# Mixed graph tower on one core: the tail with seven buffers for gated halves, eight for halves that come back, earlier weights, and last columns as 112 and 16

## The chip, the cores and the metric

One core of one Trainium2 chip. The metric is device time in microseconds (us) of one execution; smaller is better. TensorE (PE) multiplies matrices, VectorE (DVE) and ScalarE (ACT) work on elements, GpSimd (POOL) issues indirect DMAs, SyncE (SP) issues the other DMAs.

## What is computed

```python
def reference(x, cls_tok, ...):
    h = tok(x)                                  # unfold 3x3, two gated projections, per image
    h = concatenate([cls_tok, h], axis=1)       # 16 images x 3137 rows of 64
    h = h + attn(layernorm(h))                  # linear oscillator scan along each image
    h = h + ffn(layernorm(h))
    return h

def ffn(x, ...):                                # 50192 nodes; the graph spans the first 16384
    h = (x_flat @ W_gat).reshape(M, 4, 4)       # heads x experts
    e = leaky_relu(a_src[src] + a_dst[dst])     # 262144 edges and one loop for each node
    alpha = softmax of e over the edges of one dst
    agg = segment_sum(h[src] * alpha, dst)
    scores = layernorm(agg).mean over heads     # one score for each of 4 experts
    w = softmax(top 2 of scores)
    out = sum over experts of g[expert] * (gelu(x @ W1[expert] + b1) @ W2[expert] + b2)
```

## The kernel before

All engines run their own queue in the written order and meet on semaphores. The kernel has three stages.

The front (not touched) turns the images into rows, sorts the edges by destination, and writes a table row of 24 values for each node.

The middle runs the four expert networks on all nodes, 512 nodes ("a half") at a time, two halves to a pair. For the 16384 graph nodes the gates are not known yet, so the 32 halves of four experts' outputs, 128 x 1024 values (512 KB) each, are parked in DRAM (`outputs_d`). Meanwhile POOL gathers, with one indirect DMA for each of 2048 edge columns (line 796), the source rows of the sorted edges, and DVE scans them in chunks, `scan(k)`. `SIZES` holds the chunks' columns: fifteen of 128, then 96 and 32. A chunk's scan starts when its gathers have landed, and ends by freeing `scan_used`. On that, SP stores the results to `partial` (line 557). After the store of chunk 15 SP also loads the nodes' own rows (`own`, line 657) into the ring buffer which chunk 15 used, and only then stores chunk 16, in the same queue.

The tail is where most of the change lies. After the last chunk DVE and PE carry segments that cross partitions (a chain of small operations, lines 1860 to 1900) while POOL waits for the last store and gathers `fix` (line 800), which DVE uses from line 1888 on; POOL writes the corrected rows back and then gathers the results of the 16384 nodes, 128 nodes by one indirect DMA (line 811), 128 of these in five node batches, `NODE_BATCHES`, of 24, 32, 32, 24 and 16 (that is 6, 8, 8, 6 and 4 halves; halves are numbered 0 to 31 below, batches 0 to 4).

For each batch DVE waits for the gathers (line 1924), takes three differences and signals `w_in`; ACT takes their exponential, the weights (line 1251); DVE goes on at line 1930 with the node sums and `gate_fn`, the gate's arithmetic (lines 1792 to 1822), in which ACT has two more parts: a logarithm and an exponential for the standard deviation (lines 1183 and 1185), and the exponential of the gates (1187). Then come the batch's halves. For each half DVE multiplies the parked outputs, which have come back into one of four buffers `yback`, by the gates into one of three buffers `yb` (line 1943, "the gating"). PE adds the four experts and the residual `hr` up in one of four PSUM banks (lines 1064 and 1065), ACT copies the sum out (line 1258), SP stores a pair (623), loads a later pair's residual (612), and loads parked halves (651), all of it in one order.

These waits tie the tail together:

```python
dve.wait_ge(yin[hidx % 4], 16 * (hidx // 4 + 1))     # the half is back
wait(dve, S["halves_summed"], hidx - 2)              # PE has read the buffer used three halves ago
wait(pe, S["halves_out"], hidx - 3)                  # ACT has emptied the bank used four halves ago
```

ACT's queue has, for each batch, the weights, `gate_fn` and then the batch's copies, so that the weights of batch n + 1 stand behind all copies of batch n.

Of the kernel before, what the change touches and what calls it, by code (L numbers as in the profile page):

```python
# [12 lines left out]
IMAGES, CH, SIDE = 16, 64, 56  # L13
# [11 lines left out]
HEADS, EXPERTS = 4, 4  # L25
# [8 lines left out]
P = 128  # L34
COLS = EDGES // P
# [55 lines left out]
    return out  # L91

SC = 128
SIZES = [SC] * (COLS // SC - 1) + [96, 32]
SCHUNKS = len(SIZES)
FROM = [sum(SIZES[:k]) for k in range(SCHUNKS)]
assert sum(SIZES) == COLS
# [9 lines left out]
FF = NT // P  # L107
# [5 lines left out]
GATE_BATCHES = [GRAPH_NODES, GRAPH_NODES + P * GK, NODES - P * GK]  # L113
NODE_BATCHES = [(0, 24), (24, 56), (56, 88), (88, 112), (112, 128)]
NB = 32

SORT_AT = 4
SEARCH_AT = 12
# [22 lines left out]
def wait(eng, sem, value):  # L141

    if value > 0:
        eng.wait_ge(sem, value)


def build(nc, x, cls_tok, tokW1, tokb1, tokW2, tokb2, tokW3, tokb3, A_diag, Bmat, Cmat, Dvec, dtv,
# [12 lines left out]
    with ctx:  # L160
# [168 lines left out]
        mcT = carve([P + 1])[0:VW, :]  # L329
        vcT = carve([P + 1])[0:VW, :]  # L330
        exT = carve([2, P])[0:VW, :, :]
        yback = [hh[n // 2][:, n % 2, :, :].rearrange("p e n -> p (e n)")[:, 0:FF * EXPERTS * CH] for n in range(4)]

        ps = ctx.enter_context(nc.psum_tensor("ps", [P, 8 * NT]))

        def bank(n, k=1):
# [10 lines left out]
            ends_ready endsT_done cin_ready exT_in exT_done cin_done fix_in fix_ex fix_exd fixed_ready fixed_st  # L347
            expert_in th_in g_sq g_std g_e g_ex gt_ready gt_st ffx0 ffx1 ff0 ff1 out0 out1 hid_done hh_done s_done yT_done
            y_done2 y_read y_copied yst0 yst1 yo_done rows_in nrow00 nrow01 nrow10 nrow11 node_used w_in w_ex
            yin0 yin1 yin2 yin3 yb_read  # L350
            halves_gated halves_summed halves_out""".split()
        S = {n: sem(n) for n in names}
        xin = [S[f"x{n}"] for n in range(SLOTS)]
# [9 lines left out]
        ost = [S["out0"], S["out1"]]  # L363
        yst = [S["yst0"], S["yst1"]]
        nrows = [[S["nrow00"], S["nrow01"]], [S["nrow10"], S["nrow11"]]]
        yin = [S[f"yin{n}"] for n in range(4)]

        WEIGHT_LOADS = 44
        FRONT_OVER = 4
# [63 lines left out]
        def _(sp):  # L433
# [214 lines left out]


            def load_y(hidx):  # L650
                d(yback[hidx % 4], outputs_d[hidx * P:(hidx + 1) * P, :]).then_inc(yin[hidx % 4], 16)

            for hidx in range(4):
                load_y(hidx)
            for k in range(max(SCAN_AFTER_PAIR.values()) + 1, SCHUNKS - 1):
                scan_moves(k)
# [5 lines left out]
            for m in range(GRAPH_PAIRS):  # L662
                for z in range(2):
                    hidx = 2 * m + z
                    if hidx + 4 < 2 * GRAPH_PAIRS:
                        sp.wait_ge(S["yb_read"], hidx + 1)
                        load_y(hidx + 4)
                if m:
                    store_out(OUT_PAIRS + m - 1)
                    if m + 1 < GRAPH_PAIRS:  # L670
                        load_h(OUT_PAIRS + m + 1)
# [144 lines left out]
        def _(pe):  # L816
# [239 lines left out]
            for hidx in range(2 * GRAPH_PAIRS):  # L1056
                k, z = OUT_PAIRS + hidx // 2, hidx % 2
                o = bank(1 + hidx % 4)[:, 0:FF * CH]
                pe.wait_ge(S["halves_gated"], hidx + 1)
                if z == 0:  # L1060
                    pe.wait_ge(ff[k % 2], 32 * (OUT_PAIRS // 2) + 16 * ((k - OUT_PAIRS) // 2 + 1))
                wait(pe, S["halves_out"], hidx - 3)
                for ee in range(EXPERTS):
                    mm(o, ident[:, :], yb[hidx % 3][:, :, ee, :], start=ee == 0, stop=False)  # L1064
                mm(o, ident[:, :], hr[k % 2][:, z, :, :], start=False, stop=True).then_inc(S["halves_summed"], 1)  # L1065


# [1 line left out]
        def _(act):  # L1069
# [111 lines left out]
            def gate_fn(n, K, g):  # L1181
                act.wait_ge(S["g_sq"], n + 1)
                a(r1[:, 0:K], r1[:, 0:K], ACT.Ln, scale=1.0 / HE, bias=eps_c[:, :])
                nc.scalar.drain()
                a(r1[:, 0:K], r1[:, 0:K], ACT.Exp, scale=-0.5).then_inc(S["g_std"], 1)
                act.wait_ge(S["g_e"], n + 1)
                a(g, g, ACT.Exp, scale=1.0 / HEADS).then_inc(S["g_ex"], 1)
# [58 lines left out]
            a(exT, exT, ACT.Exp).then_inc(S["exT_done"], 1)  # L1246
            act.wait_ge(S["fix_ex"], 1)
            a(fm[:, 0:2, :], fm[:, 0:2, :], ACT.Exp).then_inc(S["fix_exd"], 1)
            for n, (j0, j1) in enumerate(NODE_BATCHES):
                act.wait_ge(S["w_in"], n + 1)  # L1250
                a(sw[:, :, 0:j1 - j0, :], sw[:, :, 0:j1 - j0, :], ACT.Exp).then_inc(S["w_ex"], 1)
                gate_fn(len(GATE_BATCHES) + n, j1 - j0, g1[:, j0:j1, :])
                for hidx in range(j0 // FF, j1 // FF):
                    k, z = OUT_PAIRS + hidx // 2, hidx % 2
                    act.wait_ge(S["halves_summed"], hidx + 1)
                    if z == 0:
                        act.wait_ge(ost[k % 2], 16 * (k // 2))
                    a(yo[k % 2][:, z, :, :].rearrange("p j c -> p (j c)"), bank(1 + hidx % 4)[:, 0:FF * CH], ACT.Copy)\
                        .then_inc(S["halves_out"], 1)
# [3 lines left out]
        def _(dve):  # L1263
# [645 lines left out]
            for n, (k0, k1) in enumerate(NODE_BATCHES):  # L1909
# [27 lines left out]
                v.nop().then_inc(S["node_used"], 1)  # L1937
                gate_fn(len(GATE_BATCHES) + n, K, g1[:, ks_n, :])
                for hidx in range(k0 // FF, k1 // FF):
                    dve.wait_ge(yin[hidx % 4], 16 * (hidx // 4 + 1))  # L1940
                    wait(dve, S["halves_summed"], hidx - 2)
                    gates_z = g1[:, hidx * FF:(hidx + 1) * FF, :].rearrange("p j e -> p (j e)")
                    v.tensor_tensor(yb[hidx % 3].rearrange("p j e c -> p (j e) c"),  # L1943
                                    yback[hidx % 4].rearrange("p (n c) -> p n c", c=CH),
                                    gates_z.unsqueeze(2).broadcast_to([P, FF * EXPERTS, CH]), ALU.mult)
                    v.drain()
                    v.nop().then_inc(S["halves_gated"], 1)
                    v.nop().then_inc(S["yb_read"], 1)
# [42 lines left out]
```

## Time and profile before

| what | us |
|---|---|
| median of 3 runs | 3935.76 (3934.3 to 3937.07) |
| the profiled execution's own time | 3940.46 |
| its span, first to last instruction | 3938.5 |
| POOL busy | 2467.8 |
| DVE busy | 2236.6 |
| PE busy | 1959.2 |
| ACT busy | 1172.2 |

The span is what the trace covers; the own time is 1.96 us more and belongs to the same execution. Busy time is an average over stages with different limits: POOL has most of it, as the issuer of 2048 gathers, yet in the last 240 us no single engine is busy throughout, and what counts is who waits for whom. In rows of the timeline the first number is the start in us from the span's start, the second how long it took, then the engine, its line and what it did, and in brackets how long its engine was idle ahead of it and what ended that.

### The profile page before, as it was taken

The numbers are of one execution on the slowest core, as the hardware profiler recorded it, in microseconds if no ns is written. First come the engines' busy times: TensorE is split into PE (matmuls) and PEld (weight loads), VectorE is DVE, ScalarE is ACT, GpSimd is POOL, SyncE is SP. The second block draws the span as 40 slices with busy tenths as digits, with TensorE's granted clock in tenths as the row PEclk, the third lists the DMA queues.
The fourth block names the chain that finished last, engine by engine and source line by source line (L and its number), as shares of the span: only waits on it lengthen the run. The fifth ranks groups of instructions, "written<-read, shape, count | busy, mean of one in ns | idle before, by whom it ended". The sixth has DMA issues, their size and how long they took to land. (4 is left out here: it accounts for less than half of the span.)

```text
span 3938.5 us, 28658 instructions
## 1 busy us (share of the span) xinstructions
PE 1959.2 (50%) x7633; PEld 850.9 (22%) x7633; DVE 2236.6 (57%) x3952; ACT 1172.2 (30%) x1736; POOL 2467.8 (63%) x2477
## 2 busy tenths in 40 slices
PE   0441119998876868686865036785863300000034
PEld 0111113333222323232322012332321100000023
DVE  8889987887567666767677555544322020210355
ACT  0120005554543434343433024553553300000000
POOL 1000007776777777777777777777777777777573
PEclk9975558998987989897977568997987755555567
DMA  4110004543443434444431433232332310111133
GB/s 110 26 26 0 0 11 76 100 77 69 76 70 77 78 73 75 83 71 77 81 60 27 78 51 78 67 86 69 86 112 52 111 28 10 28 10 27 39 116 127
DMA packets 651925, 247.81 MB, mean 63 GB/s; under 512 B 552260, under 2 KB 632564, under 8 KB 649332
## 3 DMA queue, kind: packets, MB, share of 16 engines
q1 hardware_dynamic: 573844, 216.69, 23.4%
q0 software_dynamic: 77920, 29.29, 7.2%
q8 instruction: 62, 1.02, 0.1%
q14 instruction: 99, 0.81, 0.1%
HBM read 152.62 MB, written 91.71 MB: 62 GB/s over the span
## 5 line engine op out<-in xcount | busy, mean ns | idle before, releaser
L796 POOL DMA_INDIRECT ring<-table,src_i x2048 | 2023.7, 988 | 661.2 <-issue 546.9
L766 POOL DMA_INDIRECT ring<-keys_d,place x128 | 147.7, 1154 | 627.6 <-DVEq L1269 587.5
L1625 DVE TENSOR_TENSOR_SCAN ad<-ns,cad,raw 128x128 f32<-128x128 f32 (+2 forms) x68 | 26.5, 451 | 745.6 <-DMA ring<-table,src_i 745.5
L1003 PE MATMUL ps<-arena 64*128 64x512 f32 x800 | 219.2, 670 | 396.8 <-DMA arena<-xnT 259.7
L898 PE MATMUL ps<-arena,w 64*128 64x448 f32 x896 | 255.4, 650 | 185.8 <-DVE arena L1668 114.6
L1050 PE MATMUL ps<-ident,ends 128*20 128x128 f32 x6 | 1.5, 414 | 596.3 <-DVEq L1865 596.3
L1123 ACT ACTIVATE ex<-ex 128x1024 f32<-128x1024 f32 (+2 forms) x17 | 17.1, 1006 | 831.0 <-DVE ex L1640 831.0
L1200 ACT ACTIVATE arena<-ps,arena 128x1024 f32<-128x1024 f32 x200 | 213.0, 1115 | 116.9 <-PE ps L1003 116.8
L1668 DVE TENSOR_TENSOR arena<-arena,ps 128x448 f32<-128x448 f32 x297 | 172.1, 616 | 115.5 <-ACT ps L1117 115.3
L911 PE MATMUL ps<-arena,w 128*64 128x448 f32 x896 | 216.5, 606 | 39.3 <-issue 39.3
L1117 ACT ACTIVATE ps<-ps,tb 128x448 f32<-128x448 f32 x297 | 169.6, 605 | 210.1 <-PE ps L898 190.2
L1682 DVE TENSOR_TENSOR_SCAN arena<-ps,carry,arena 128x448 f32<-128x448 f32 x122 | 130.7, 1131 | 163.2 <-ACT arena L1166 163.1
L1312 DVE TENSOR_TENSOR res<-res 128x512 f32<-128x512 f32 (+1 forms) x259 | 208.0, 803 | 13.2
L1836 DVE TENSOR_TENSOR arena<-ps,arena 128x1024 f32<-128x1024 f32 x68 | 83.3, 1225 | 221.1 <-PE ps L1025 220.6
L1313 DVE TENSOR_TENSOR res<-res 128x512 f32<-128x512 f32 (+1 forms) x259 | 206.5, 797 | 0.0
L1014 PE MATMUL ps<-arena 128*64 128x512 f32 x800 | 194.1, 606 | 0.0
L1003 PEld LDWEIGHTS ps<-arena 64*128 64x128 f32 x800 | 74.3, 201 | 534.4 <-issue 238.0
L888 PE MATMUL ps<-arena,w 128*64 128x448 f32 x896 | 186.6, 559 | 0.0
L773 POOL DMA_INDIRECT adst_d<-res,place x128 | 147.3, 1151 | 62.5 <-issue 38.2
L853 PE MATMUL ps<-ident,res 128*128 128x128 f32 x224 | 54.0, 422 | 243.2 <-DVE res L1335 193.2
L1207 ACT ACTIVATE arena<-ps,arena 128x512 f32<-128x512 f32 x200 | 126.6, 684 | 140.1 <-PE ps L1014 139.7
L1117 ACT ACTIVATE arena<-ps,tb 128x448 f32<-128x448 f32 x207 | 121.5, 631 | 128.9 <-PE ps L898 101.0
(346 smaller groups left out, 3952.1 us busy)
## 6 DMA issues: line engine op xcount, KB each, us to landing
arena<-in_x SPq DMA_DIRECT2D x304, 110.0 KB
ring<-table,src_i POOLq DMA_INDIRECT x2048
partial<-res SPq DMA_DIRECT2D x15, 1536.0 KB, 6.1
arena<-in_x SPq DMA_DIRECT2D x160, 140.0 KB
outputs_d<-arena SPq DMA_DIRECT2D x32, 512.0 KB, 2.8
arena<-outputs_d SPq DMA_DIRECT2D x32, 512.0 KB, 4.9
arena<-xnT SPq DMA_DIRECT2D x100, 128.0 KB, 3.1
arena<-h_tok SPq DMA_DIRECT2D x50, 256.0 KB
```

The lines of the kernel that those rows point to most:

```text
L766: g.indirect_dma_start(out=blocks[:, k, :], out_offset=None, in_=keys_d[:, :], in_offset=off(ap=place[:, k:k + 1], axis=0)).then_inc(done, 16)
L796: g.indirect_dma_start(out=ring[k % 2][:, j - FROM[k], :], out_offset=None, in_=table[0:GRAPH_NODES, :], in_offset=off(ap=src_i[:, j:j + 1 ...
L888: mm(o[lower_upper(z), :], w1[:, i, :], tap_view(s, 2 * i + z), start=i == 0, stop=False, skip_group_check=True)
L898: mm(bank(1 + (2 * i + z) % 3)[:, 0:CHUNK], w2[lower_upper(z), i * P:(i + 1) * P], h1[lower_upper(z), :], start=True, stop=True).then_inc( ...
L911: mm(bank(4)[lower_upper(z), 0:CHUNK], w3[:, i, :], prod[:, 2 * i + z, :], start=i == 0, stop=False, skip_group_check=True)
L1003: m = mm(hid[ee % 2][:, z * NT:(z + 1) * NT], fw1[lower_upper(z), ee, :], xf[q][lower_upper(z), :], start=True, stop=True)
L1014: m = mm(sy[lower_upper(h), t * NT:(t + 1) * NT], fw2[:, ee, :], hh[k % 2][:, z, ee, :], start=True, stop=True)
L1117: a(gate_of(s, t), bank(1 + t % 3)[:, 0:CHUNK], ACT.Sigmoid, bias=tb2[:, t // 2:t // 2 + 1])\
L1200: a(hh[k % 2][:, :, ee, :], hid[ee % 2].rearrange("p (z n) -> p z n", z=2), ACT.Gelu, bias=fb1[:, ee:ee + 1]).then_inc(S["hh_done"], 1)
L1312: v.tensor_tensor(d4[:, :, 0:halves], low, high2, ALU.min)
L1313: v.tensor_tensor(d4[:, :, halves:size], high, low2, ALU.max)
L1668: v.tensor_tensor(r3(prod[:, t, :]), tap_view(s, t), r3(gate_of(s, t)), ALU.mult)\
```

## The change

Four edits:

- The last two chunks have 112 and 16 columns in place of 96 and 32.
- Gated halves get seven buffers (the three of `yb`, two of `ycopy` and two of `yT`, which the middle stage no longer needs), so that DVE waits for the sum of the half seven back in place of three back.
- Halves that come back get eight buffers in place of four (all of `hh`); SP loads eight ahead.
- ACT takes the weights of batch n + 1 ahead of the last three copies of batch n.

```diff
-SIZES = [SC] * (COLS // SC - 1) + [96, 32]
+SIZES = [SC] * (COLS // SC - 1) + [112, 16]
...
+BACK = 8
+AHEAD = 3
...
-        yback = [hh[n // 2][:, n % 2, :, :].rearrange("p e n -> p (e n)")[:, 0:FF * EXPERTS * CH] for n in range(4)]
+        words = FF * EXPERTS * CH
+        yback = [hh[n // 4].rearrange("p z e n -> p (z e n)")[:, n % 4 * words:(n % 4 + 1) * words] for n in range(BACK)]
+        gated_y = yb + [t.rearrange("p (j e c) -> p j e c", j=FF, e=EXPERTS) for t in ycopy] + \
+            [t.rearrange("p t n -> p (t n)").rearrange("p (j e c) -> p j e c", j=FF, e=EXPERTS) for t in yT]
+        GATED = len(gated_y)
...
-            for hidx in range(4):
+            for hidx in range(BACK):
                 load_y(hidx)
...
-                    if hidx + 4 < 2 * GRAPH_PAIRS:
+                    if hidx + BACK < 2 * GRAPH_PAIRS:
                         sp.wait_ge(S["yb_read"], hidx + 1)
-                        load_y(hidx + 4)
+                        load_y(hidx + BACK)
...
-                    mm(o, ident[:, :], yb[hidx % 3][:, :, ee, :], start=ee == 0, stop=False)
+                    mm(o, ident[:, :], gated_y[hidx % GATED][:, :, ee, :], start=ee == 0, stop=False)
...
-            for n, (j0, j1) in enumerate(NODE_BATCHES):
+
+            def weights(n):
+                j0, j1 = NODE_BATCHES[n]
                 act.wait_ge(S["w_in"], n + 1)
                 a(sw[:, :, 0:j1 - j0, :], sw[:, :, 0:j1 - j0, :], ACT.Exp).then_inc(S["w_ex"], 1)
+
+            weights(0)
+            for n, (j0, j1) in enumerate(NODE_BATCHES):
                 gate_fn(len(GATE_BATCHES) + n, j1 - j0, g1[:, j0:j1, :])
                 for hidx in range(j0 // FF, j1 // FF):
+                    if n + 1 < len(NODE_BATCHES) and hidx == j1 // FF - AHEAD:
+                        weights(n + 1)
...
-                    dve.wait_ge(yin[hidx % 4], 16 * (hidx // 4 + 1))
-                    wait(dve, S["halves_summed"], hidx - 2)
+                    dve.wait_ge(yin[hidx % BACK], 16 * (hidx // BACK + 1))
+                    wait(dve, S["halves_summed"], hidx - GATED + 1)
...
-                    v.tensor_tensor(yb[hidx % 3].rearrange("p j e c -> p (j e) c"),
-                                    yback[hidx % 4].rearrange("p (n c) -> p n c", c=CH),
+                    v.tensor_tensor(gated_y[hidx % GATED].rearrange("p j e c -> p (j e) c"),
+                                    yback[hidx % BACK].rearrange("p (n c) -> p n c", c=CH),
```

On ACT's queue this is the end of batch 2 and the start of batch 3 before (L1258 is the copy of a half, L1251 the weights, L1183 the logarithm; the waits are semaphores):

```order
L1258 ACTIVATE arena<-ps 128x256 [waits out1,halves_summed]
L1258 ACTIVATE arena<-ps 128x256 [waits halves_summed]
L1258 ACTIVATE arena<-ps 128x256 [waits out0,halves_summed]
L1258 ACTIVATE arena<-ps 128x256 [waits halves_summed]
L1251 ACTIVATE arena<-arena 128x2x96 [waits w_in]
L1183 ACTIVATE arena<-arena,eps_c 128x24 [waits g_sq]
L1185 ACTIVATE arena<-arena 128x24
L1187 ACTIVATE arena<-arena 128x96 [waits g_e]
```

And the same place of the change, whose lines are some 6 to 13 higher (L1271 is the copy, L1259 the weights, L1189 the logarithm):

```order
L1271 ACTIVATE arena<-ps 128x256 [waits out0,halves_summed]
L1271 ACTIVATE arena<-ps 128x256 [waits halves_summed]
L1271 ACTIVATE arena<-ps 128x256 [waits out1,halves_summed]
L1259 ACTIVATE arena<-arena 128x2x96 [waits w_in]
L1271 ACTIVATE arena<-ps 128x256 [waits halves_summed]
L1271 ACTIVATE arena<-ps 128x256 [waits out0,halves_summed]
L1271 ACTIVATE arena<-ps 128x256 [waits halves_summed]
L1189 ACTIVATE arena<-arena,eps_c 128x24 [waits g_sq]
```

The weights, the only one that waits for `w_in`, have moved up past three copies; the logarithm now follows the last copy directly.

On SP's queue this is the place between the scans and the first node batch, before (L557 stores a chunk's results, L552 loads raw values of a later chunk, L657 loads the own rows, L651 brings a parked half back):

```order
L557 DMA partial<-res 128x3072 [waits scan_used]
L552 DMA raw<-adst_d 128x512
L557 DMA partial<-res 128x3072 [waits scan_used]
L552 DMA raw<-adst_d 128x384
L557 DMA partial<-res 128x3072 [waits scan_used]
L552 DMA raw<-adst_d 128x128
L557 DMA partial<-res 128x2304 [waits scan_used]
L657 DMA ring<-table 128x32x96
L557 DMA partial<-res 128x768 [waits scan_used]
L651 DMA arena<-outputs_d 128x1024 [waits yb_read] x4
```

And of the change (L563, L558, L663 and L657 are the same four):

```order
L563 DMA partial<-res 128x3072 [waits scan_used]
L558 DMA raw<-adst_d 128x512
L563 DMA partial<-res 128x3072 [waits scan_used]
L558 DMA raw<-adst_d 128x448
L563 DMA partial<-res 128x3072 [waits scan_used]
L558 DMA raw<-adst_d 128x64
L563 DMA partial<-res 128x2688 [waits scan_used]
L663 DMA ring<-table 128x32x96
L563 DMA partial<-res 128x384 [waits scan_used]
L657 DMA arena<-outputs_d 128x1024 [waits yb_read] x4
```

Nothing has changed its place here; the store ahead of the own rows has grown from 2304 to 2688 values in a partition, and the one behind them has shrunk from 768 to 384.

## Rows read from the trace of the kernel before

**Rows 1.** Timeline, last two scans: start and last copy of each, own rows, fix.
```profile
3646.92 1.34 DVE L1625 TENSOR_TENSOR_SCAN ad<-ns,cad,raw 128x96 f32<-128x96 f32 x4 [99.86 <-DMA ring<-table,src_i]
...
3665.89 0.18 DVE L1659 COPY car<-res 128x24 f32<-128x24 f32 x1
...
3666.65 0.77 SPq L657 DMA_DIRECT2D ring<-table  x1
...
3689.90 0.84 DVE L1625 TENSOR_TENSOR_SCAN ad<-ns,cad,raw 128x32 f32<-128x32 f32 x4 [23.83 <-DMA ring<-table,src_i]
...
3699.81 0.18 DVE L1659 COPY car<-res 128x24 f32<-128x24 f32 x1
...
3702.61 0.94 POOL L800 DMA_INDIRECT fix<-partial,idx  x1 [14.21 <-DMA partial<-res]
...
3707.52 0.17 DVE L1888 COPY fm<-fix 128x4 f32<-128x4 f32 x1
```

**Rows 2.** Waits from 3660 us on; columns: total us, times, longest.
```profile
DVE arena L1924 <- DMA ring<-partial,ends_i: 57.3, 3, 32.7
...
DVE arena L1943 <- PE ps L1065: 24.5, 17, 2.7
```

**Rows 3.** Timeline, batch 2: the gating's start, one gather, two copies, what follows.
```profile
3850.96 1.23 DVE L1943 TENSOR_TENSOR arena<-arena 128x1024 f32<-128x1024 f32 x1 [0.19 <-issue]
...
3862.88 0.94 POOL L811 DMA_INDIRECT ring<-partial,ends_i  x1 [0.30 <-issue]
...
3867.90 0.39 ACT L1258 ACTIVATE arena<-ps 128x256 f32<-128x256 f32 x1 [2.20 <-PE ps L1065]
...
3875.91 0.38 ACT L1258 ACTIVATE arena<-ps 128x256 f32<-128x256 f32 x1 [1.77 <-PE ps L1065]
...
3876.58 0.27 DVE L1930 TENSOR_TENSOR arena<-ring,arena 128x96 f32<-128x96 f32 x1 [6.16 <-ACT arena L1251]
...
3883.80 0.32 ACT L1183 ACTIVATE arena<-arena,eps_c 128x24 f32<-128x24 f32 x1 [7.25 <-DVEq L1269]
```

**Rows 4.** Timeline, batch 3 from its first gating operation to that of batch 4.
```profile
3891.51 1.23 DVE L1943 TENSOR_TENSOR arena<-arena 128x1024 f32<-128x1024 f32 x1 [0.19 <-issue]
...
3903.21 0.38 ACT L1258 ACTIVATE arena<-ps 128x256 f32<-128x256 f32 x1 [2.85 <-PE ps L1065]
...
3910.30 0.22 DVE L1930 TENSOR_TENSOR arena<-ring,arena 128x64 f32<-128x64 f32 x1 [4.67 <-ACT arena L1251]
...
3923.24 1.23 DVE L1943 TENSOR_TENSOR arena<-arena 128x1024 f32<-128x1024 f32 x1 [0.19 <-issue]
```

**Rows 5.** Timeline of PE: first four-expert sum of half 16.
```profile
3860.73 1.96 PE L1064 MATMUL ps<-arena,ident 128*128 128x256 f32 x8 [1.54 <-DVEq L1946]
```

**Rows 6.** Timeline, gathers beside the gating of batches 0 and 1.
```profile
3760.67 1.82 POOL L811 DMA_INDIRECT ring<-partial,ends_i  x1 [0.31 <-issue]
...
3772.48 0.94 POOL L811 DMA_INDIRECT ring<-partial,ends_i  x1 [0.31 <-issue]
...
3806.44 1.23 DVE L1943 TENSOR_TENSOR arena<-arena 128x1024 f32<-128x1024 f32 x1 [0.19 <-issue]
...
3807.95 1.23 DVE L1943 TENSOR_TENSOR arena<-arena 128x1024 f32<-128x1024 f32 x1 [0.28 <-issue]
...
3808.79 1.21 POOL L811 DMA_INDIRECT ring<-partial,ends_i  x1 [0.30 <-issue]
...
3824.76 0.95 POOL L811 DMA_INDIRECT ring<-partial,ends_i  x1 [0.30 <-issue]
```

**Rows 7.** DMA issues; the last number is us from issue to landing.
```profile
ring<-table SPq DMA_DIRECT2D x1, 0.4 KB, 11.7
...
fix<-partial,idx POOLq DMA_INDIRECT x1, 2.3
```

**Rows 8.** Windows between batches 3 and 4; the third number from the right is the granted clock.
```profile
3914.00:3917.00 3.00, 0.00 (x0) 0.00 (x0) 2.57 (x7) 0.53 (x2) 0.00 (x0) 0.68 0.00 0
```

**Rows 9.** Timeline of PE: first sums of half 28, batch 4.
```profile
3924.55 3.78 PE L1064 MATMUL ps<-arena,ident 128*128 128x256 f32 x8 [14.89 <-DVEq L1946]
```

More of the change, by code:

```diff
@@ L349, in build @@
             y_done2 y_read y_copied yst0 yst1 yo_done rows_in nrow00 nrow01 nrow10 nrow11 node_used w_in w_ex
-            yin0 yin1 yin2 yin3 yb_read
+            yin0 yin1 yin2 yin3 yin4 yin5 yin6 yin7 yb_read
             halves_gated halves_summed halves_out""".split()
@@ L365, in build @@
         nrows = [[S["nrow00"], S["nrow01"]], [S["nrow10"], S["nrow11"]]]
-        yin = [S[f"yin{n}"] for n in range(4)]
+        yin = [S[f"yin{n}"] for n in range(BACK)]
         WEIGHT_LOADS = 44
@@ L650, in load_y @@
             def load_y(hidx):
-                d(yback[hidx % 4], outputs_d[hidx * P:(hidx + 1) * P, :]).then_inc(yin[hidx % 4], 16)
-            for hidx in range(4):
+                d(yback[hidx % BACK], outputs_d[hidx * P:(hidx + 1) * P, :]).then_inc(yin[hidx % BACK], 16)
+            for hidx in range(BACK):
                 load_y(hidx)
```

## Prediction

> **What bounds the kernel now.** I read the waits of the last 280 us first, because every edit acts there, and then the timeline, batch by batch. Three stretches follow each other.
>
> The first ends the scans: the last 32 columns are scanned from 3689.90 to 3699.81, then the last store lands and POOL gathers `fix` at 3702.61 [rows 1]. DVE and PE work there with little idle time; POOL's node gathers start only after it.
>
> In the second, up to the start of batch 2, the gathers set the pace. Three of the five batches, 0, 1 and 2, begin with a wait for them, 57.3 us in all [rows 2]. What DVE, PE or ACT save in batches 0 and 1 is only waited for again, unless it lets POOL issue its gathers sooner.
>
> In the third, from batch 2 on, the queues set the pace. Call the start of a batch's first gating T; T2 is 3850.96 [rows 3], T3 3891.51, T4 3923.24 [rows 4]. DVE gates three halves ahead and then waits for PE's sums, 17 such waits with 24.5 us in the tail [rows 2]. When it has gated its last half and taken the next batch's differences, it waits for the weights, 6.16 us in batch 3 [rows 3] and 4.67 in batch 4 [rows 4], because ACT takes them only after its last copy. The reader is to see the distance from that copy's start to DVE's next step: 3875.91 to 3876.58 is 0.67 us [rows 3]. The copy, and with it the PE that feeds it, is what ends last.
>
> PE has a limit of its own: half 16 started 1.54 us late [rows 5]. The row names DVE's gating, but half 16, the third of its batch, had been gated by T2 + 2 x 1.51 + 1.23, 3855.2 (1.51 is the gating's pace [rows 6]); the other thing that PE waits for there is the pair's residual, which SP loads behind two parked halves. Seven buffers do not alter that, so I leave PE's pace as it is.
>
> **The last three copies (weights earlier).** In batch 2 (halves 14 to 21) the weights now follow the copy of half 18, the fifth, at 3867.90, T2 + 16.94. With the 0.67 DVE goes on at T2 + 17.61. Before, it went on at 3876.58, T2 + 25.62 [rows 3]. That is 8.01 us less, if DVE and the gathers are ready by then. DVE's gating, back to back, starts every 1.51 us [rows 6], so eight end at T2 + 7 x 1.51 + 1.23 = T2 + 11.8; three short differences add about 1 us. The last gather of batch 3 was issued at 3862.88, T2 + 11.92 [rows 3]; with 2.3 us to landing, as for `fix` [rows 7], and the differences, DVE signals at about T2 + 15.2. Both are before the copy, so the copy decides. This is where the buffers matter: with three of them DVE was ready only at 3876.58 - 6.16 = 3870.42, T2 + 19.5, so the earlier weights alone would have gained some 6 us at most.
>
> In batch 3 (halves 22 to 27) the third copy stands at 3903.21, T3 + 11.70; DVE goes on at T3 + 12.37 in place of T3 + 18.79 (3910.30) [rows 4]: 6.42 us. Its gating ends at T3 + 5 x 1.51 + 1.23 = T3 + 8.8, ready by about 9.8.
>
> The three copies left stand ahead of the logarithm on ACT, which costs nothing as long as they are done by its turn. Before, the logarithm came 7.22 us after line 1930 (3883.80 [rows 3]), so now its turn is T2 + 24.8; the last copy starts at T2 + 24.95 and takes 0.38. It is half a microsecond late at most, beside DVE's two operations between its signal and its wait (lines 1799 and 1802). No cost; if the copies are later than I think, each microsecond is one. In batches 0 and 1 ACT stops before the last three copies until the next gathers land. PE does not need them: it can be four banks ahead of the copies, and three are left. SP then stores and loads the next residual late, but at once after the weights, and DVE has the whole node arithmetic, T3 - 3876.58 = 14.9 us for such a batch, before PE needs it.
>
> The eight buffers for halves that come back let SP load eight ahead; the count of loads in front of each residual is the same until the last batches, where there are fewer. I cost them at nothing: DVE would otherwise wait for `yin` once it gates at 1.51 us.
>
> **The gathers.** A gather without company starts 1.25 us after the last (0.94 and 0.30 idle). Beside the gating it takes 1.82 or 1.21 [rows 6]. The second ends at 3810.00, 0.82 us after a gating operation did (3807.95 + 1.23): it waits for that operation. Where DVE gates at PE's pace, a gather can take 2.12 with its pause; back to back they go at the gating's 1.51. So gating without pauses holds POOL up less. Batch 0: seven periods took 3772.48 - 3760.67 = 11.81; one long one of 2.12, five of 1.51 and one of 1.25 make 10.92, which is 0.89 less. Batch 1: ten took 3824.76 - 3808.79 = 15.97 [rows 6]; seven of 1.51 and three of 1.25 make 14.32, which is 1.65 less. Batch 2 then starts 2.54 us sooner. The bounds are 0 and, if gathers waited for nothing, 11.81 - 8.75 + 15.97 - 12.5 = 6.5; I take the value built from the rows of unpaused gating.
>
> The Trainium skill ("SBUF — State Buffer", section "Who interferes with whom") says that a VectorE instruction with two SBUF inputs contends with a GpSimd instruction that reads SBUF, but also that `tensor_tensor` was not seen to stall DMA. By the second the gathers would not be held up at all, this term would be 0 and the time 3919.1; the row of 1.82 us beside gating speaks against it.
>
> **The last columns.** From 96 to 32 columns a scan shrinks from 3665.89 - 3646.92 = 18.97 to 9.91 us [rows 1], 0.1416 for a column. Sixteen fewer take 2.27 off the last scan and put 2.27 on the one before, which hides beside the gathers: it starts 16 gathers (20.0 us) later, at 3666.9, and ends after 21.24 at 3688.2, before the last columns are there (3689.90, when DVE starts). Its margin is 1.7 us. So the chain of the segments starts 2.27 sooner, and DVE wants `fix` at 3707.52 - 2.27 = 3705.25.
>
> Now what stands in that queue. The own rows were issued 0.76 after chunk 15's last copy (3666.65) and landed 11.7 later [rows 1, 7], with nothing behind them. The 11.7 covered 1152 KB of results ahead of them and 1536 KB of their own; 192 KB more are, by their share, 0.8 us. They go out at 3688.9 now and land at 3701.4. The last store, issued about 3697.7, cannot pass them, and its 192 KB add 0.8 again: 3702.2. `fix` was issued at 3702.61 before and will be at 3702.2 or so; it lands 2.3 later, 3704.5, and DVE has 0.7 us to spare. Gain 2.27; bounds 0 (the store is 3 us later than this) and 3.3 (the last gathers land up to 1 us sooner, since chunk 15's store and the own rows no longer run beside them).
>
> **Sum.** 8.01 + 6.42 + 2.54 + 2.27 = 19.24. Batch 4, from T4 to the end, keeps its 3938.5 - 3923.24 = 15.26. Span 3919.3, the profiled execution's own 3940.46 becomes 3921.2. That execution was 4.7 above the median of the three runs; against the median, 3935.76 - 19.24 = 3916.5.
>
> **Rivals.**
>
> *The store behind the own rows decides:* `fix` comes no sooner. Then 2.27 is lost: 3918.8. For it: the own rows fill the queue for 11.7 us [rows 7]; against: 0.7 us of margin, worked out from bytes.
>
> *The gathers are held up as before:* 3919.1.
>
> *PE is faster:* the residuals arrive sooner as fewer loads stand ahead, and half 16 gains its 1.54 us [rows 5], or the clock stays up between batches 3 and 4. In the window from 3914 to 3917 the granted clock was 0.68 [rows 8], a mean of full (2.4 GHz) and half, so it fell about 1.1 us in, at 3915.1. PE's last sum of batch 3 had ended as its copy began, 3910.30 - 0.67 = 3909.6 [rows 4], 5.5 us before. Eight matmuls of batch 4 took 3.78 us [rows 9] where they take 1.96 at full clock [rows 5]. The pause of 14.89 [rows 9] shrinks by 6.42 to 8.5 us, still longer than 5.5, so I expect the fall again. Were it not so: about 2 us. Either: 3914.5; both: 3913.
>
> *Something else keeps batches 3 and 4 where they are* (the change doesn't do what it says): for instance batch 3's gathers land after T2 + 23. Then only 2.54 + 2.27 are left: 3931. If one of the two batches only, about 3924. Against: gathers issued by T2 + 11.92.
>
> *Slower: gathers starve.* With DVE never pausing over 0.28 us, POOL might not get in between two gating operations at all. Batch 0 then holds one gather for 5 x 1.51 + 1.23 = 8.8 us, 5.7 more than forecast; batch 1 for 11.8, 8.7 more; and batch 3's gathers land some 9 us later, past the copy, 7 more. 3916.5 + 21.4 = 3937.9, above before. It decides once over 19.2 us are lost. Against: the first three operations of batch 1 already run 1.51 apart, and a gather begins and ends beside them in 1.21 [rows 6]. The same section of the Trainium skill calls the shared port pair an exclusive lock on which the loser blocks for the other's whole instruction; the trace agrees that a gather waits for one operation's end, and no row shows it wait for two.
>
> **How the numbers follow.** All four terms as computed: 0.58. Store decides or gathers as before (3919): 0.17. PE faster (3913 to 3914.5): 0.15. One batch lost (about 3924): 0.05; both (3931): 0.03; starved: 0.02. The three runs span 2.8 us, which I add on either side by half. Without the last three cases the times go from 3913 to 3919.1; with the bounds of the columns (3.3) and some of the gathers' below, and one lost batch above, 3910 to 3924. A measurement tells 0.2%, 7.9 us, from no change. Everything below 3927.9 is faster, 0.95; the cases of 3931 and 3937.9 are the same, 0.05. I take 0.01 off the first for a slower end by something not named here: 0.94, 0.05, 0.01.
>
> **What would show it.** After: DVE's step at line 1930's counterpart at T2 + 17.6 and T3 + 12.4; weights on ACT ahead of three copies; gating 1.51 apart throughout a batch, with no wait for PE; gathers 1.51 apart beside it; T2 some 4.8 us sooner; the last scan 7.6 us long and `fix` waiting no longer than DVE's chain. I am wrong if DVE waits for the gathers at batch 3 beyond T2 + 17, if PE's residual waits grow when SP loads eight ahead, or if DVE waits for `fix`.

## The result and the profile after

The changed kernel takes 3922.99 us (median of 6 runs, 3917.46 to 3926.22), and the kernel before, beside it on the same chip, 3937.13 (6 runs, 3934.3 to 3940.81): a ratio of 0.9963, 95% interval 0.995 to 0.9976. It is faster, by 14.1 us in the medians where 19.24 was forecast. The profiled execution took 3922.89, its span is 3921.1.

Two executions of one kernel differ by several us before the tail begins, so I measure the tail from the issue of the last column gather, POOL's last instruction of the scans. Before, that was (timeline of POOL):

```profile
3687.46 0.94 POOL L796 DMA_INDIRECT ring<-table,src_i  x1 [0.30 <-issue]
...
3712.90 0.97 POOL L811 DMA_INDIRECT ring<-partial,ends_i  x1 [1.43 <-DMA partial<-fixed,idx]
```

From there to the end of the span is 3938.5 - 3687.46 = 251.04 us, and to the first node gather 25.44. The same of the change, with the rows that answer to [rows 1] (timeline):

```profile
3667.66 1.48 DVE L1638 TENSOR_TENSOR_SCAN ad<-ns,cad,raw 128x112 f32<-128x112 f32 x4 [119.79 <-DMA ring<-table,src_i]
...
3687.55 1.06 POOL L802 DMA_INDIRECT ring<-table,src_i  x1 [0.30 <-issue]
3688.66 0.18 DVE L1672 COPY car<-res 128x24 f32<-128x24 f32 x1
3689.43 0.77 SPq L663 DMA_DIRECT2D ring<-table  x1
3690.10 0.72 DVE L1638 TENSOR_TENSOR_SCAN ad<-ns,cad,raw 128x16 f32<-128x16 f32 x4 [1.26 <-DMA ring<-table,src_i]
3697.94 0.18 DVE L1672 COPY car<-res 128x24 f32<-128x24 f32 x1
...
3701.47 0.94 POOL L806 DMA_INDIRECT fix<-partial,idx  x1 [12.86 <-DMA partial<-res]
...
3705.86 0.17 DVE L1901 COPY fm<-fix 128x4 f32<-128x4 f32 x1
...
3711.24 0.97 POOL L817 DMA_INDIRECT ring<-partial,ends_i  x1 [1.43 <-DMA partial<-fixed,idx]
```

The tail is 3921.1 - 3687.55 = 233.55, which is 17.49 less. The first node gather comes 23.69 after the last column gather, 1.75 sooner. DVE takes `fix` with no wait: the last scan runs 7.84 us, and the own rows start late, as forecast.

The new columns move the starting point too, which this count leaves out. Counted from the 200th column gather ahead of it, the last one is issued 257.80 us later in the kernel before and 257.12 in the change; the three traces with the old columns have 257.70 to 257.83, the ten with the new ones 256.70 to 257.13. With the old columns POOL waits once, just behind the landing of the own rows, for earlier gathers to land, 1.31 to 1.46 us in the three traces (timeline of before):

```profile
3678.72 0.94 POOL L796 DMA_INDIRECT ring<-table,src_i  x1 [1.37 <-DMA ring<-table,src_i]
```

With the new columns, where the own rows start behind the last column gather, there is no such wait in the traces. So some 0.7 us of the gain lie ahead of the tail.

Gathers beside the gating of batches 0 and 1 (timeline of POOL; to [rows 6]):

```profile
3759.08 1.81 POOL L817 DMA_INDIRECT ring<-partial,ends_i  x1 [0.30 <-issue]
3761.19 1.14 POOL L817 DMA_INDIRECT ring<-partial,ends_i  x1 [0.30 <-issue]
...
3807.62 1.21 POOL L817 DMA_INDIRECT ring<-partial,ends_i  x1 [0.30 <-issue]
3809.14 1.21 POOL L817 DMA_INDIRECT ring<-partial,ends_i  x1 [0.30 <-issue]
```

One long gather, then one for each gating operation, 1.43 to 1.52 us apart. T2 is 3846.72, 135.48 after the first node gather; before it was 138.06 [rows 3].

Batches 2 to 4 (timeline; to [rows 3 to 5, 9]; L1956 is the gating, L1937 the first difference, L1943 the step after the weights, L1259 the weights, L1271 the copy):

```profile
3846.72 1.23 DVE L1956 TENSOR_TENSOR arena<-arena 128x1024 f32<-128x1024 f32 x1 [0.19 <-issue]
...
3856.93 1.97 PE L1070 MATMUL ps<-arena,ident 128*128 128x256 f32 x8 [1.83 <-issue]
...
3857.63 1.23 DVE L1956 TENSOR_TENSOR arena<-arena 128x1024 f32<-128x1024 f32 x1 [0.28 <-issue]
3858.47 1.20 POOL L817 DMA_INDIRECT ring<-partial,ends_i  x1 [0.30 <-issue]
...
3863.68 0.38 ACT L1271 ACTIVATE arena<-ps 128x256 f32<-128x256 f32 x1 [1.77 <-PE ps L1071]
3864.00 0.26 DVE L1937 TENSOR_TENSOR arena<-ring,arena 128x96 f32<-128x96 f32 x1 [5.14 <-DMA ring<-partial,ends_i]
...
3865.39 0.26 DVE L1943 TENSOR_TENSOR arena<-ring,arena 128x96 f32<-128x96 f32 x1 [0.46 <-ACT arena L1259]
...
3880.46 1.23 DVE L1956 TENSOR_TENSOR arena<-arena 128x1024 f32<-128x1024 f32 x1 [0.19 <-issue]
...
3892.36 0.38 ACT L1271 ACTIVATE arena<-ps 128x256 f32<-128x256 f32 x1 [2.92 <-PE ps L1071]
3892.64 0.30 ACT L1259 ACTIVATE arena<-arena 128x128 f32<-128x128 f32 x1
3892.98 0.23 DVE L1943 TENSOR_TENSOR arena<-ring,arena 128x64 f32<-128x64 f32 x1 [2.63 <-ACT arena L1259]
...
3907.24 3.78 PE L1070 MATMUL ps<-arena,ident 128*128 128x256 f32 x8 [8.44 <-DVEq L1959]
```

In batch 2 the copy of half 18 starts at T2 + 16.96, where it was expected. But DVE is not ready: it has gated its last half at 3857.63 + 1.23 and then waits 5.14 us for batch 3's gathers. It goes on at T2 + 18.67, not T2 + 17.61. In batch 3 the copy decides: 3892.36 to 3892.98, T3 + 12.52 (T3 is 3880.46).

The waits of the tail (from 3660 us on; to [rows 2]):

```profile
DVE arena L1937 <- DMA ring<-partial,ends_i: 67.6, 4, 32.8
...
PE ps L1070 <- issue: 5.2, 4, 2.5
...
DVE arena L1956 <- PE ps L1071: 0.6, 2, 0.3
```

Of DVE's 17 waits for PE's sums, 24.5 us, two are left with 0.6. A fourth wait for the gathers is new.

DMA issues of the change from T2 to T2 + 12 (to [rows 7]; last number: median us to landing):

```profile
arena<-outputs_d SPq DMA_DIRECT2D x6, 512.0 KB, 6.4
...
ring<-partial,ends_i POOLq DMA_INDIRECT x9, 5.4
```

Two windows, TensorE's granted clock third from the right (to [rows 8]), in the pause between batches 3 and 4:

```profile
3898.00:3901.00 3.00, 0.80 (x4) 0.37 (x2) 2.45 (x8) 0.79 (x3) 0.00 (x0) 0.98 0.27 89
3901.00:3904.00 3.00, 0.00 (x0) 0.00 (x0) 2.19 (x11) 0.00 (x0) 0.00 (x0) 0.50 0.34 92
```

The clock still falls to half (1.2 GHz) in the shorter pause, and batch 4 starts with eight matmuls that take 3.78 us again.

### The profile page after: what moved, and what is told of

It is laid out like the page before. It is cut to its first block and busy times, and to the rows that moved or that the text cites. A ratio compares the mean times of both kernels' runs of the same rounds, so it can differ in the third digit from the quotient of the medians.

```text
span 3921.1 us, 28654 instructions
## 1 busy us (share of the span) xinstructions
PE 1957.5 (50%) x7633; PEld 850.4 (22%) x7633; DVE 2237.1 (57%) x3952; ACT 1170.2 (30%) x1736; POOL 2463.0 (63%) x2477
```

## Experiments

What I held after the result: each part of the change works as predicted, but batch 3's gathers land late because the DMA engines are full of parked halves (D). The rivals: the eight loads ahead come in bursts and cause this (C), or something other than bytes does. Medians, ratios and intervals are of timed runs; all other times are read from one trace of each kernel. "Tail" counts from the last column gather, 251.04 us before. Where an expectation names a tail of 205 to 210, it counts from the first node gather, 225.60 before and 209.86 in the change.

**The weights alone**, with three gated buffers, four back and the old columns. All that is left of the change is

```diff
+                    if n + 1 < len(NODE_BATCHES) and hidx == j1 // FF - AHEAD:
+                        weights(n + 1)
```

> Of the four edits only the earlier weights (ahead of a batch's last three copies); three gating buffers, four buffers that come back, columns 96 and 32. Theory A (what held batches 3 and 4 was the place of the weights behind the copies, and the buffers only let DVE be ready in time): DVE, still gating at PE's pace, is ready 6.16 us before its step in batch 3 and 4.67 before that in batch 4, so the step after the weights comes at T2 + 20.0 in place of T2 + 25.6, and at T3 + 14.6 in place of T3 + 18.8; 9.8 us in all, span about 3929. Rival B (the buffers did the work): span within 2 us of before, 3936 to 3939.

3928.11 us (10 runs) against 3938.23 (25 runs of before): 0.9976, interval 0.9966 to 0.9985. Tail 242.19, 8.85 less. DVE goes on at T2 + 20.13 and T3 + 14.94, 5.49 and 3.85 sooner, as A expected. Timeline, batch 2 (L1957 is the gating, L1938 and L1944 the difference and the step after the weights):

```profile
3869.06 1.22 DVE L1957 TENSOR_TENSOR arena<-arena 128x1024 f32<-128x1024 f32 x1 [1.66 <-PE ps L1072]
3870.57 0.26 DVE L1938 TENSOR_TENSOR arena<-ring,arena 128x96 f32<-128x96 f32 x1 [0.28 <-issue]
...
3871.96 0.26 DVE L1944 TENSOR_TENSOR arena<-ring,arena 128x96 f32<-128x96 f32 x1 [0.46 <-ACT arena L1260]
```

With three buffers the gating ends so late that nothing else is waited for: "some 6 us at most" held.

**The buffers alone**: seven and eight, the weights behind all copies, the old columns.

```diff
-                    if n + 1 < len(NODE_BATCHES) and hidx == j1 // FF - AHEAD:
-                        weights(n + 1)
...
+                if n + 1 < len(NODE_BATCHES):
+                    weights(n + 1)
```

> Of the four edits only the buffers: seven for gated halves and eight that come back; weights behind all copies of the batch before, columns 96 and 32. Theory A: DVE gates without pauses, but its steps after the weights stay at T2 + 25.6 and T3 + 18.8; only the gathers of batches 0 and 1 are held less, 2.5 us, span about 3936. Rival B: most of the gain is here, span below 3930.

3933.48 (10 runs), 0.9992, interval 0.9982 to 1.0002. Tail 246.98, 4.06 less, of which 2.36 lie between the first node gather and T2, 1.27 in batch 2 and 0.38 behind T4. Timeline (L1937 is the difference, L1943 the step after the weights):

```profile
3863.08 0.33 DVE L1937 TENSOR_TENSOR arena<-ring,arena 128x96 f32<-128x96 f32 x1 [5.09 <-DMA ring<-partial,ends_i]
...
3870.21 0.26 DVE L1943 TENSOR_TENSOR arena<-ring,arena 128x96 f32<-128x96 f32 x1 [6.12 <-ACT arena L1259]
```

The wait for the gathers is here as well, but the copies hide it. Weights and buffers save 8.85 and 4.06 apart; together with 1.75 for the columns that is 14.66 of the 17.49. The other 2.8 comes only with both: the steps stand at T2 + 18.67 and T3 + 12.52 in the change, at T2 + 20.13 and T3 + 14.94 with the weights alone. These are single traces; three of the change spread over 2.0 us.

**The columns alone**, everything else as before.

```diff
-SIZES = [SC] * (COLS // SC - 1) + [96, 32]
+SIZES = [SC] * (COLS // SC - 1) + [112, 16]
```

> Of the four edits only the last columns, 112 and 16. Theory A: the last scan is about 2 us shorter, the store behind the own rows lands 0.7 later after its issue but still ahead of DVE's need, and the first node gather is issued 1.7 us sooner; everything behind it shifts by that, span about 3936.8. Rival E (the store decides): DVE waits for the gather of fix, and the first node gather is not sooner, 0 us.

3936.95 (10 runs), 0.9998, interval 0.9988 to 1.0007: too small for the timing. The trace tells it (POOL, last column gather and first node gather):

```profile
3680.18 1.06 POOL L803 DMA_INDIRECT ring<-table,src_i  x1 [0.30 <-issue]
...
3703.88 0.97 POOL L818 DMA_INDIRECT ring<-partial,ends_i  x1 [1.43 <-DMA partial<-fixed,idx]
```

23.70 us lie between them. In the three traces with the old columns it is 25.43 or 25.44, in the traces with the new ones 23.36 to 23.74: 1.7 to 2.1 us, beside the 0.7 ahead of the tail. DVE takes `fix` with no wait here too, so E falls.

Behind the first node gather this kernel is the kernel before, so its trace is a second one of the old tail. From that gather to the end are 225.32 us (225.60 before), but T2 comes 139.05 after it (138.06), and the steps stand at T2 + 23.84 and T3 + 19.13 (25.62 and 18.79). Single stretches differ by up to 1.8 us between two traces, their sum by 0.3.

**Four buffers back**, the change else.

```diff
-BACK = 8
+BACK = 4
```

> The whole change, but four buffers that come back in place of eight, so that a load can be issued only when the half four back has been gated. Theory C (eight loads ahead are sent in bursts, which fill the DMA engines and make batch 3's gathers land late): the gathers land sooner, DVE's step at T2 + 17.6 in place of T2 + 18.7, a microsecond faster than the change. Rival D (the loads are the same ones either way, and the gathers land late beside them in any order): the wait for batch 3's gathers stays, DVE's step at T2 + 18.5 or later, and gating pauses for loads; 0 to 3 us slower than the change.

3919.11 (4 runs), 0.9951, interval 0.9935 to 0.9968; tail 235.92, 2.4 longer than the mean of three traces of the change (233.55, 232.49 and 234.51). Timeline, batch 2:

```profile
3853.70 1.22 DVE L1956 TENSOR_TENSOR arena<-arena 128x1024 f32<-128x1024 f32 x1 [1.65 <-DMA arena<-outputs_d]
...
3859.93 0.26 DVE L1937 TENSOR_TENSOR arena<-ring,arena 128x96 f32<-128x96 f32 x1 [3.49 <-DMA ring<-partial,ends_i]
```

DVE waits for halves to come back, as the prediction said it would. Batch 3's differences start at T2 + 17.38, no sooner than with eight (17.28, 16.83 and 17.66 in the three traces): C falls.

**Small loads.** From the ninth parked half on only 64 of each row's 1024 values come back; the rest of those outputs is left out.

```diff
-                d(yback[hidx % BACK], outputs_d[hidx * P:(hidx + 1) * P, :]).then_inc(yin[hidx % BACK], 16)
+                n = FF * EXPERTS * CH if hidx < BACK else CH
+                d(yback[hidx % BACK][:, 0:n], outputs_d[hidx * P:(hidx + 1) * P, 0:n]).then_inc(yin[hidx % BACK], 16)
```

> The change, but from the ninth parked half on only 64 of its 1024 values in a partition come back (the rest of the buffer keeps old values, so that part of the expert sums is left out). Theory D (batch 3's gathers land late, and PE's residuals too, because the parked halves' 512 KB each fill the DMA engines): DVE takes batch 3's differences at about T2 + 14.5 in place of T2 + 17.3, PE no longer waits for residuals, the step after the weights comes at T2 + 15.7 and T3 + 11.5, and the tail is about 206 us. Rival F (POOL issues them late, or DVE is not done): differences stay beyond T2 + 17, tail 209 or more.

One run: 3915.19. Tail 230.54. Timeline, batch 2 (T2 is 3841.99; L1938 and L1944 as above), and the DMA issues from T2 to T2 + 12:

```profile
3853.73 1.21 POOL L818 DMA_INDIRECT ring<-partial,ends_i  x1 [0.30 <-issue]
...
3856.36 0.26 DVE L1938 TENSOR_TENSOR arena<-ring,arena 128x96 f32<-128x96 f32 x1 [2.25 <-DMA ring<-partial,ends_i]
...
3858.32 0.26 DVE L1944 TENSOR_TENSOR arena<-ring,arena 128x96 f32<-128x96 f32 x1 [1.02 <-ACT arena L1260]
```

```profile
arena<-outputs_d SPq DMA_DIRECT2D x6, 32.0 KB, 1.7
ring<-partial,ends_i POOLq DMA_INDIRECT x9, 2.6
```

The last gather goes out at T2 + 11.74 as in the change (11.75), with as many loads in the queue, and is there after 2.63 us in place of 5.53. SP's queue moved no fewer packets in that window (1507, in the change 1355), but 1.04 MB in place of 2.85: the bytes do it. The steps come at T2 + 16.33 and T3 + 11.36, and from the first node gather to the end are 206.85 us, about what D expected. PE waits for a residual once, 0.36 us. DVE now waits for the weights again, behind the copy: that is the order which the prediction had assumed.

**Residuals first.** SP stores a pair and loads the next residual ahead of the parked halves of the turn.

```diff
             for m in range(GRAPH_PAIRS):
+                if m:
+                    store_out(OUT_PAIRS + m - 1)
+                    if m + 1 < GRAPH_PAIRS:
+                        load_h(OUT_PAIRS + m + 1)
                 for z in range(2):
...
-                if m:
-                    store_out(OUT_PAIRS + m - 1)
-                    if m + 1 < GRAPH_PAIRS:
-                        load_h(OUT_PAIRS + m + 1)
```

> The change, but SP stores a finished pair and loads the next residual ahead of the parked halves of the same step, not behind them. Theory D: PE's waits for residuals, up to 2.5 us in a batch, shrink to under 0.5, the fifth copy of batch 2 comes at about T2 + 15.5 in place of T2 + 17.0; the gathers still land beside the loads, so DVE's step is at T2 + 16.5 to 18.5, and in batch 4 at T3 + 11.5 to 12; tail 207.5 to 209.5. Rival G (residuals wait for their own latency, not for what stands ahead): PE's waits stay, tail 210.

3921.05 (6 runs) against 3943.3 (12 runs of before): 0.9942, interval 0.9924 to 0.996. Tail 231.9. PE's waits from 3660 us on (to the same row of the change) are

```profile
PE ps L1070 <- issue: 2.7, 3, 1.5
```

in place of 5.2, and those of 2.49 us at half 8 and 1.83 at half 16 are gone. In the change one more, 0.90 us at half 24, is put down to DVE's gating, which had long been done; with such waits counted, PE's pauses inside batches are 6.1, 6.9 and 8.5 us in the three traces of the change and 2.7 here. So G falls. From the first node gather to the end are 208.54 us. The fifth copy of batch 2 comes at T2 + 15.77, and batch 4's step at T3 + 10.37 in place of 12.52. Batch 3's stays at T2 + 18.49: its gathers land 5.35 us after issue, and the copy, now sooner, is not what is waited for.

**The same with the weights ahead of four copies.**

```diff
-AHEAD = 3
+AHEAD = 4
```

> As the kernel with the residual first, and the weights ahead of the last four copies of a batch in place of three. Theory A (the copy ahead of the weights decides): DVE's step in batch 4 moves from about T3 + 11.7 to T3 + 10.5, when DVE itself is ready, and batch 3's stays, since its gathers decide; tail 206.5 to 208.5. Rival H (the four copies left make ACT's logarithm late, and DVE waits for it instead): the step is sooner, but the time from it to batch 4's first gating grows from 12.95 by as much, tail unchanged.

3927.6 (6 runs), 0.9949, interval 0.9931 to 0.9968. Tail 231.94, T2 + 18.73 and T3 + 10.29: nothing more, since the copy decides in neither batch. A little of H shows in batch 4: the logarithm follows straight on the last of the four copies, and from the step to the first gating are 13.25 us in place of 12.94.

**The change again**, beside these three.

> The change itself once more, beside the kernels of this call. Between executions the time up to the last scan varies by several us whatever the kernel, so the tail is read from POOL's first node gather to the end: 225.6 us before, 209.9 in the first trace of the change. Both theories expect 209.5 to 210.5 again, and DVE's step after the weights at T2 + 18.7 and T3 + 12.5.

3927.88 (7 runs), 0.996, interval 0.9942 to 0.9977. Tail 232.49, and 209.11 from the first node gather, 0.4 under what was expected, with the steps at T2 + 18.23 and T3 + 12.61.

**Loads later.** Residuals first, and the loads of halves 22 to 29 held back behind batch 2's turns; all values come back.

```diff
             for m in range(GRAPH_PAIRS):
-                for z in range(2):
-                    hidx = 2 * m + z
-                    if hidx + BACK < 2 * GRAPH_PAIRS:
-                        sp.wait_ge(S["yb_read"], hidx + 1)
-                        load_y(hidx + BACK)
                 if m:
                     store_out(OUT_PAIRS + m - 1)
                     if m + 1 < GRAPH_PAIRS:
                         load_h(OUT_PAIRS + m + 1)
+                if m in (7, 8, 9):
+                    continue
+                for hidx in range(14, 22) if m == 10 else (2 * m, 2 * m + 1):
+                    if hidx + BACK < 2 * GRAPH_PAIRS:
+                        sp.wait_ge(S["yb_read"], hidx + 1)
+                        load_y(hidx + BACK)
```

> The change with residuals first in SP's order, and the loads of halves 22 to 29 held until the store and the residual of batch 2's third turn are issued, about T2 + 18, so that no parked half comes in while batch 3's last gathers land. Theory D (the bytes of the parked halves made those gathers land some 5.4 us after their issue): they land 2.6 after it, DVE takes its differences at T2 + 14.4 and goes on after the weights at T2 + 16.4, where the copy of half 18 decides (15.8 + 0.67), against 18.5 with residuals first alone; T3 + 10.4 as there; tail from the first node gather about 206. Rival K: the parked halves, 4 MB at about 380 GB/s, 11 us from T2 + 18 on, are late for batch 3 (T3 is T2 + 31.4): DVE's gating in batch 3 then starts with waits of over 1 us, and what batch 3 gains is lost there; tail 208 to 210.

3916.03 (5 runs) against 3936.4 (9 runs of before): 0.9943, interval 0.9929 to 0.9956. Tail 231.08, and 207.65 from the first node gather, 1.65 more than expected. The steps come at T2 + 16.94 and T3 + 11.38. The last gather lands 3.79 us after its issue, neither the 2.6 that D expected nor 5.4. SP's store and residual, 512 KB, go out 0.59 us behind it. The held loads cost nothing: batch 3's gating starts every 1.51 us (K falls).

**Loads later, weights ahead of four copies.**

> The same with the weights ahead of the last four copies. By D DVE is ready at T2 + 15.3, after the copy of half 17 (about T2 + 13.4), so the differences alone decide: T2 + 15.8; T3 + 10.3, since DVE is ready there at T3 + 9.8 to 10.3 either way; tail about 205.5, half a us less than with three. Rival M: four copies left behind the weights come too late for ACT's logarithm of the next batch, which then waits: tail 206.5 or more, with the step from the weights to the next gating over 15.1 us in batch 3.

3915.23 (5 runs), 0.9947, interval 0.9933 to 0.9961. Timeline (T2 is 3842.73; L1938, L1944, L1957 as above, L629 stores a pair, L657 brings parked halves back):

```profile
3854.48 1.21 POOL L818 DMA_INDIRECT ring<-partial,ends_i  x1 [0.30 <-issue]
3855.74 0.38 SPq L629 DMA_DIRECT2D out<-arena  x1
...
3857.15 0.26 DVE L1938 TENSOR_TENSOR arena<-ring,arena 128x96 f32<-128x96 f32 x1 [2.29 <-DMA ring<-partial,ends_i]
...
3858.55 0.27 DVE L1944 TENSOR_TENSOR arena<-ring,arena 128x96 f32<-128x96 f32 x1 [0.46 <-ACT arena L1260]
...
3860.99 4.63 SPq L657 DMA_DIRECT2D arena<-outputs_d  x8
...
3873.59 1.23 DVE L1957 TENSOR_TENSOR arena<-arena 128x1024 f32<-128x1024 f32 x1 [0.18 <-issue]
```

Here the store follows the last gather by 1.26 us, and the gather is there after 2.67. That the store's distance makes the difference between 3.79 and 2.67 is read from these two traces alone. The steps come at T2 + 15.82 and T3 + 10.29; from the step at T2 + 15.82 to batch 3's first gating are 15.04 us, no more than in the change (15.07), so M falls. Tail 228.99, and 205.27 from the first node gather, which the expectation put at 205.5.

**The change a third time**, beside these two.

> The change itself beside the two, on the same chip. Tail 209 to 210 again; if D holds, the two others are faster by 3 to 4 us in the tail, 0.1% of the time, which the medians may just show.

3915.16 (5 runs), 0.9946, interval 0.9933 to 0.996; tail 234.51, and 210.81 from the first node gather, 0.8 over what was expected. In the traces the last version's tail is shorter than the change's by 4.5 us on the mean, 0.12%; the medians (3915.23 and 3915.16) do not show it, since runs of one kernel spread over 6 to 9 us.

## Why the prediction came out as it did

**Faster, and by the four terms: right.** In the tail 17.49 us came of the 19.24, with the 0.7 ahead of it 18.2. The terms, forecast and measured: step after the weights in batch 2, 8.01 and 6.95; in batch 3, 6.42 and 6.27; gathers, 2.54 and 2.58; columns, 2.27 and 1.75. The rest is -0.14 where batch 3's node arithmetic took 15.07 us in place of 14.93, and 0.08 from batch 4 on. How the gain divides holds for this pair of traces: against the second trace of the old tail (the columns alone) the first three terms are 5.17, 6.61 and 3.57, together 15.4 where the first pair has 15.8. That single terms meet the forecast to 0.2 us or less is in part luck; the sum is steadier.

**The step that failed** is in the first term: "with 2.3 us to landing, as for `fix`". Batch 3's last gather took 5.5, so DVE signalled at T2 + 18.2 and not T2 + 15.2, and "the copy decides" was wrong for batch 2, by 1.06 us. The prediction had named this as a sign of being wrong, a wait for the gathers at batch 3 beyond T2 + 17; it lasted to T2 + 17.28. The copy itself stood at T2 + 16.96, forecast 16.94. `fix` [rows 7] is gathered while the engines are otherwise idle. The gathers of the stretch itself had the right number in the kernel before; its DMA issues from T2 to T2 + 12 read

```profile
ring<-partial,ends_i POOLq DMA_INDIRECT x9, 5.1
```

It stayed unseen because DVE, gating at PE's pace with three buffers, took its differences later still, at T2 + 18.52, and found the gathers there (timeline before):

```profile
3869.48 0.26 DVE L1924 TENSOR_TENSOR arena<-ring,arena 128x96 f32<-128x96 f32 x1 [0.28 <-issue]
```

The small loads and the loads held back show the cause: the bytes that come in beside those gathers. The Trainium skill ("DMA: Bandwidth & Descriptors", section "Latency and other measured facts") says that a DMA's fixed cost of about 2 us shrinks and grows with the load on HBM; the direction agrees with 2.3 or 2.6 and 5.4 here, but which part of the path is slow no run here tells apart.

**Gathers: right, by its mechanism.** One gather for each gating operation, and 2.58 us; against the second trace of the old tail it is 3.57, so that 2.58 meets 2.54 is luck. With small loads the gathers beside batch 1's gating are 1.51 to 1.52 us apart as well (1.60 at its start), so they keep time with the gating and not with the loads. The Trainium skill's sentence in "SBUF — State Buffer" ("Who interferes with whom") that `tensor_tensor` was not seen to stall DMA would have made it 0; here the gathers were held.

**Columns: right mechanism, and nearly the right size.** In the tail 1.75 came of 2.27. The last scan, up to its last copy, took 7.84, not 7.64 (0.20 short), it starts 0.11 later after the last column gather (2.55 us, before 3689.90 - 3687.46 = 2.44), and from that copy to DVE's use of `fix` are 7.92 us, before 7.71. Together 0.52. Against it stand the 0.7 ahead of the tail, which the prediction had named as its upper bound ("the last gathers land up to 1 us sooner") and not counted. The queue was kinder than worked out, the own rows landing 11.3 us after their issue with more ahead of them, not 12.5: `fix` went out 3.29 us after the last store's issue at 3698.18, with time to spare, so the rival of the store did not come.

**Rivals.** Starving gathers did not come: none waited for two gating operations. PE gained nothing that shows: its pauses inside batches are 6.1, 6.9 and 8.5 us in the three traces of the change, 7.2 before. The clock fell again in the pause of 8.44 us, as forecast, but 2.1 us after PE's last sum, and 5.2 and 3.0 us after it in the other two traces of the change; the 5.5 us of the prediction is one trace's value. Whether residuals could come sooner is SP's order, as "residuals first" shows, not the buffers.

**The time itself.** 3922.99 is 6.5 above the forecast: 1.1 of it is the smaller sum, and 1.37 that the kernel before ran at 3937.13 beside it. The other 4.0 no trace shows. I put them down to the front, whose last column gather went out anywhere from 3680.18 to 3693.86 in the traces of kernels with these columns, for reasons not studied here. It fits that the change's median is 14.1 us below that of before in the first comparison, and 15.4 and 21.2 in the two later ones.

## What to carry to other kernels

When a wait is taken away, the next one behind it has to be priced in its own stretch: take the landing time of the transfers that it stands for from that stretch, beside that traffic, and not from a quieter one. Large loads delay the small transfers beside them that are needed first, here whether four or eight were ahead; hold them until the small ones are in. And where runs differ by more than an edit is worth, count from an event that the edit does not move, check that it doesn't, and read a stretch from more than one trace.

## What the hardware showed

A gather of 128 rows landed 2.3 us after its issue with quiet DMA engines (`fix`), 2.6 beside small loads, 3.8 with one store and one residual of 256 KB each issued 0.6 us behind it, and 4.4 to 5.5 (the last gather of batch 3 in three traces of the change) beside 512 KB loads that kept the engines' mean busy share near 1:

```profile
3855.72:3858.72 3.00, 1.79 (x8) 1.63 (x9) 2.43 (x3) 0.00 (x0) 2.39 (x3) 1.00 1.05 393
```

(a window of the change; the last two numbers are DMA share and GB/s). In the corresponding window of the small loads, with 0.54 and 131 GB/s, the landing took half as long.
